# An adaptive-norm attention and mixture-of-experts kernel: stacks of its own for each batch, rows in strides, both batches' projections first

## The edit

Each batch has its own pair of stacks: the first batch's lie in the storage of `hT`, which the experts use later, the second's in `qst` and `kst`. The loaded w1 moves from `hT` to the second half of `pT`, so the first exponentials of that half wait for its split. A stack's group now takes every sixth row instead of 16 adjacent ones. Both batches' norms, projections and transfers come ahead of the first maxima; the second batch's transfers no longer wait for the first batch's scores, and stand in the queue ahead of the first minus-maxima. The low halves of w1 are taken on GpSimd instead of VectorE, during the maxima; the memsets on GpSimd are reordered. TensorE gets 6 and 8 filler matmuls (`fill`) whose results nobody reads.

```diff
-        w1 = hT[:, :, :, :].rearrange("p r f t -> p (r f t)").rearrange("p (e f) -> p e f", e=E)
+        w1 = pT[:, 1, :, :, :].rearrange("p h k t -> p (h k t)").rearrange("p (e f) -> p e f", e=E)
+        first_stacks = hT[:, :, :, :].rearrange("p r f t -> p (r f t)").bitcast(BF16).rearrange("p (i h t) -> p i h t", i=2, h=H0)
+        QST, KST = (first_stacks[:, 0, :, :], qst[:, :, :]), (first_stacks[:, 1, :, :], kst[:, :, :])
...
# sync
-                        sp.dma_start(dst[g * DH0:(g + 1) * DH0, :, :], parts[:, b, which, part, :]).then_inc(s[loaded], 16)
+                        sp.dma_start(dst[g:STACK:PARTS, :, :], parts[:, b, which, part, :]).then_inc(s[loaded], 16)
...
-            for high in (True, False):
-                stack(0, 0, high)
-                stack(0, 1, high)
-            for n in range(3):
+            for b in range(B):
+                for high in (True, False):
+                    stack(b, 0, high)
+                    stack(b, 1, high)
+            for n in range(2):
                 minus_max(n)
             sp.dma_start(w2[:, :, :, :], a["w2"]).then_inc(s["ld_moe"], 16)
-            sp.wait_ge(s["sT_ps"], HALVES * H0 * 2)
-            for high in (True, False):
-                stack(1, 0, high)
-                stack(1, 1, high)
+            minus_max(2)
...
# gpsimd
+            pool.memset(KST[0][STACK:STACK + 3, 0:GROUP, :], 1.0).then_inc(s["kones"], 1)
...
+            pool.wait_ge(s["xs_ok"], B)
+            pool.memset(KST[0][STACK:STACK + 3, GROUP:H0, :], 1.0).then_inc(s["kones"], 1)
...
-            pool.memset(kst[STACK:STACK + 3, :, :], 1.0).then_inc(s["kones"], 1)
+            for c in range(E // 2):
+                if c % 2 == 0:
+                    pool.wait_ge(s["smax_red"], c * GROUP + 1)
+                if c == 2:
+                    pool.wait_ge(s["nparts_ok"], 1)
+                pool.wait_ge(s["w1_high"], c + 1)
+                high, low, whole = (t[:, 2 * c:2 * c + 2, :].rearrange("p e f -> p (e f)") for t in (w1h, w1l, w1))
+                pool.tensor_tensor(low, whole, high.bitcast(F32), ALU.subtract).then_inc(s["w1_ok"], 1)
+            pool.wait_ge(s["w1_ok"], E // 2)
+            pool.wait_ge(s["nparts_ok"], 2)
+            pool.memset(KST[1][STACK:STACK + 3, :, :], 1.0).then_inc(s["kones"], 1)
...
# tensor
+            def fill(bank, count):
+
+                for _ in range(count):
+                    mm(PB[:, bank, 0:P], ones[:, :], ones[:, :], start=True, stop=True)
...
+            pe.wait_ge(s["sdem_ok"], 1)
+            fill(SMALL, 6)
             spread_std(0)
+            spread_std(1)
             pe.wait_ge(s["xn_ok"], 1)
             pe.wait_ge(s["std_ok"], B)
             project(0, "q", 0)
             project(0, "k", 1)
             pe.wait_ge(s["sdemk_ok"], 1)
+            pe.wait_ge(s["yc_ok"], B)
+            pe.wait_ge(s["xn_ok"], B)
+            project(1, "q", 5)
+            project(1, "k", 7)
             project(0, "v", 2)
-            spread_std(1)
+            project(1, "v", 6)
+            fill(SMALL, 8)
...
             for h in range(GROUP + 1):
                 max_scores(0, h)
-                project(1, "qk"[h // NT], (5, 7)[h // NT], (h % NT,))
...
-            project(1, "v", 6)
             attn_out(0)
...
# scalar: probs
+                    if u == 0 and hh == 2 * GROUP:
+                        act.wait_ge(s["w1_ok"], E // 2)
...
             scale_shift(0)
+            scale_shift(1)
             round_w1(0)
-            round_w1(1)
             heads(0, 0, 0)
             heads(0, 1, 1)
-            round_w1(2)
-            round_w1(3)
-            scale_shift(1)
             heads(1, 0, 5)
+            heads(1, 1, 7)
+            for c in range(1, E // 2):
+                round_w1(c)
+            load_table(ACT.Exp)
             max_rows(0)
-            load_table(ACT.Exp)
-            heads(1, 1, 7)
...
# vector
             std_diag(0)
+            std_diag(1)
             scale_norm(0)
+            scale_norm(1)
+            second_weights()
             low_parts(0, 0, 0)
             low_parts(0, 1, 1)
-            std_diag(1)
-            second_weights()
-            scale_norm(1)
+            low_parts(1, 0, 5)
+            low_parts(1, 1, 7)
             value_tiles(0, 2)
-            for c in range(E // 2):
-                split_w1(c)
+            value_tiles(1, 6)
             row_max(0, range(0, GROUP))
             minus_max(0)
             row_max(0, range(GROUP, H0))
             minus_max(1)
-            low_parts(1, 0, 5)
-            row_max(1, range(0, 6))
-            low_parts(1, 1, 7)
-            row_max(1, range(6, H0))
+            row_max(1)
```

More of the change, by code:

```diff
@@ L152, in build @@
         diag = pT[:, 0, 0:B, :, 0:P]
-        sqw = pT[:, 1, 0, 0:3, 0:D]
-        w1 = hT[:, :, :, :].rearrange("p r f t -> p (r f t)").rearrange("p (e f) -> p e f", e=E)
+        sqw = pT[:, 0, B, 0:3, 0:D]
+        w1 = pT[:, 1, :, :, :].rearrange("p h k t -> p (h k t)").rearrange("p (e f) -> p e f", e=E)
+        first_stacks = hT[:, :, :, :].rearrange("p r f t -> p (r f t)").bitcast(BF16).rearrange("p (i h t) -> p i h t", i=2, h=H0)
+        QST, KST = (first_stacks[:, 0, :, :], qst[:, :, :]), (first_stacks[:, 1, :, :], kst[:, :, :])
         x1T = y
@@ L261, in stack @@
             def stack(b, which, high):
-                dst, order, ready, loaded = ((qst, Q_PARTS, "qhi_ok" if high else "qparts_ok", f"qst_ld{b}"),
-                                             (kst, K_PARTS, "khi_ok" if high else "kparts_ok", f"kst_ld{b}"))[which]
+                dst, order, ready, loaded = ((QST[b], Q_PARTS, "qhi_ok" if high else "qparts_ok", f"qst_ld{b}"),
+                                             (KST[b], K_PARTS, "khi_ok" if high else "kparts_ok", f"kst_ld{b}"))[which]
                 sp.wait_ge(s[ready], b + 1)
@@ L275, in minus_max @@
                 for i in range(TU):
-                    sp.dma_start(qst[STACK:STACK + 3, heads, queries(u, i)], nmT[i * rows:(i + 1) * rows, n % 2, :]).then_inc(s[f"nm_ld{n}"], 16)
+                    sp.dma_start(QST[u // HALVES][STACK:STACK + 3, heads, queries(u, i)], nmT[i * rows:(i + 1) * rows, n % 2, :]).then_inc(s[f"nm_ld{n}"], 16)
             def store(u):
@@ L304, in _ @@
             pool.memset(eps_col[:, 1:2], 1e-5).then_inc(s["const_ok"], 1)
+            pool.memset(vaug[:, :, :, :], 0.0).then_inc(s["vaug_zero"], 1)
+            pool.wait_ge(s["vaug_zero"], 1)
+            pool.memset(vaug[:, :, :, DH0:DH0 + 1], 1.0).then_inc(s["vaug_ok"], 1)
+            pool.wait_ge(s["vaug_ok"], 1)
+            pool.memset(KST[0][STACK:STACK + 3, 0:GROUP, :], 1.0).then_inc(s["kones"], 1)
+            pool.wait_ge(s["kones"], 1)
             pool.wait_ge(s["ld_early"], 16)
@@ L308, in _ @@
             pool.tensor_tensor(sqw, w, w, ALU.mult).then_inc(s["sqw_ok"], 1)
-            pool.memset(vaug[:, :, :, :], 0.0).then_inc(s["vaug_zero"], 1)
-            pool.wait_ge(s["vaug_zero"], 1)
-            pool.memset(vaug[:, :, :, DH0:DH0 + 1], 1.0).then_inc(s["vaug_ok"], 1)
+            pool.wait_ge(s["sqw_ok"], 1)
+            pool.wait_ge(s["xs_ok"], B)
+            pool.memset(KST[0][STACK:STACK + 3, GROUP:H0, :], 1.0).then_inc(s["kones"], 1)
+            pool.wait_ge(s["kones"], 2)
             for b in range(B):
@@ L318, in _ @@
             pool.wait_ge(s["xy_ok"], B)
-            pool.memset(kst[STACK:STACK + 3, :, :], 1.0).then_inc(s["kones"], 1)
+            for c in range(E // 2):
[9 more added lines that the diff above has]
+            pool.memset(KST[1][STACK:STACK + 3, :, :], 1.0).then_inc(s["kones"], 1)
+            pool.wait_ge(s["kones"], 3)
             def add_scaled(u, e):
@@ L422, in max_scores @@
                         pe.wait_ge(s["smax_red"], n - 1)
-                    mm(PB[:, MAXB + n % 2, :], qst[0:STACK, h, queries(u, i)], kst[0:STACK, h, :],
+                    mm(PB[:, MAXB + n % 2, :], QST[u // HALVES][0:STACK, h, queries(u, i)], KST[u // HALVES][0:STACK, h, :],
                        start=True, stop=True).then_inc(s["smax_ps"], 1)
@@ L440, in prob_scores @@
                         kt = 2 * half + j
-                        last = mm(PB[:, PROBB + n % 2, j * UT:(j + 1) * UT], kst[0:STACK + 3, h, kt * P:(kt + 1) * P],
-                                  qst[0:STACK + 3, h, queries(u)], start=True, stop=True)
+                        last = mm(PB[:, PROBB + n % 2, j * UT:(j + 1) * UT], KST[u // HALVES][0:STACK + 3, h, kt * P:(kt + 1) * P],
+                                  QST[u // HALVES][0:STACK + 3, h, queries(u)], start=True, stop=True)
                     last.then_inc(s["sT_ps"], 1)
@@ L563, in _ @@
             PAUSE = (2,) + (2 * RING - 1,) * (U - 1)
-            pe.wait_ge(s["kones"], 1)
+            pe.wait_ge(s["kones"], 2)
             pe.wait_ge(s["qst_ld0"], 16 * PARTS)
             pe.wait_ge(s["kst_ld0"], 16 * PARTS)
-            pe.wait_ge(s["xn_ok"], B)
-            pe.wait_ge(s["yc_ok"], B)
             for h in range(GROUP + 1):
```

(4 more changed lines are left out.)

## What the kernel has to compute

```python
# x: (2, 512, 128)
y = clip((x * styles) @ weight.T * dcoefs + bias)            # modulated linear
xn = layernorm(y) * norm_w + norm_b
for e in range(4):                                           # block e of 128 tokens uses m = 128 >> e inputs
    q, k, v = (xn[..., :m] @ w[:, :m].T + b for w, b in ...) 
attn = softmax(q @ k.T * 128 ** -0.5) @ v                    # 8 heads
x1 = x + y + pad(attn[..., :m] @ o_w[:m, :m] + o_b[:m])
kx = modulated_linear(x1)                                    # keys = queries = values
x2 = modulated_linear(softmax(kx @ kx.T / 8 ** 0.5) @ kx)    # 16 heads, within a token
out = x1 + sum_e combine[e] * (gelu(x2 @ W1[e] + b1[e]) @ W2[e] + b2[e])   # top 2 of 8 experts
```

## Where the time went without the edit

| | |
|---|---|
| time, median of 3 | 275.97 us |
| profiled execution, its own time | 273.74 us |
| its span | 272.0 us |
| PE busy | 229.0 us (84%) |
| PEld busy | 174.5 us (64%) |
| DVE busy | 173.9 us (64%) |
| ACT busy | 138.6 us (51%) |
| POOL busy | 29.3 us (11%) |
| granted TensorE clock, mean | 0.862 |

### Profiler output for the unedited kernel

One profiled execution on the slowest core, in us unless ns is written; L12 is line 12 of the kernel. 1 busy time (PEld: TensorE's weight loads), 2 busy tenths in 40 slices (PEclk: granted clock), 3 DMA queues, 4 the chain that ended last, 5 costly groups with the idle time before them and its releaser, 6 DMA issues.

```text
span 272.0 us, 4161 instructions
## 1 busy us (share of the span) xinstructions
PE 229.0 (84%) x1609; PEld 174.5 (64%) x1609; DVE 173.9 (64%) x345; ACT 138.6 (51%) x291; POOL 29.3 (11%) x27
## 2 busy tenths in 40 slices
PE   3967609999887945999789999978999989999995
PEld 3455504444441324778557977955799879889995
DVE  2543886889667953879695288769718669550112
ACT  1224310367238232445867845587786865565540
POOL 3450000000032000030000260000023400000000
PEclk9985555559965685699999999999999999999999
DMA  6900990000061791000000000000000000000000
GB/s 177 374 0 15 126 90 2 2 1 0 2 243 69 99 118 17 0 0 4 1 2 0 2 0 19 5 0 2 0 0 4 19 2 0 2 20 2 0 0 22
DMA packets 5745, 9.83 MB, mean 36 GB/s; under 512 B 790, under 2 KB 4958, under 8 KB 5470
## 3 DMA queue, kind: packets, MB, share of 16 engines
q1 hardware_dynamic: 5726, 9.56, 17.1%
HBM read 5.84 MB, written 0.52 MB: 23 GB/s over the span
## 4 chain that ended last, share of the span: by engine, by line
PE 55%; DVE 19%; ACT 10%; DMA 7%; SPq 4%; issue 3%; POOL 1%; DVEq 0%; ACTq 0%
PE PB L557 16%; PE PB L423 7%; PE PB L537 5%; DVE nmax L973 4%; PE PB L404 4%; PE PB L539 4%; PE PB L538 4%; ACT hT L820 4%; SPq L268 4%; DVE weighted L1058 3%; DMA qst<-parts 3%; DVE weighted L1045 3%; DMA kst<-parts 3%; PE PB L441 3%; ACT pT L752 2%
## 5 line engine op out<-in xcount | busy, mean ns | idle before, releaser
L820 ACT ACTIVATE hT<-PB,early_in 128x256 f32<-128x256 f32 x128 | 50.9, 473 | 30.8 <-PE PB L539 30.6
L557 PE MATMUL PB<-w,hT 128*128 128x128 f32 x512 | 63.1, 276 | 0.2 <-ACT hT L820 0.2
L557 PEld LDWEIGHTS PB<-w,hT 128*128 128x128 f32 x512 | 60.2, 192 | 0.8 <-ACT hT L820 0.4
L973 DVE TENSOR_REDUCE nmax<-PB 128x1 f32<-128x512 f32 x64 | 40.6, 684 | 11.0 <-PE PB L423 10.6
L537 PE MATMUL PB<-x2h,w1h 128*128 128x256 f32 x128 | 41.8, 327 | 2.1 <-ACT hT L820 1.7
L752 ACT ACTIVATE pT<-PB 128x512 f32<-128x512 f32 x64 | 35.1, 595 | 12.1 <-PE PB L441 11.6
L423 PE MATMUL PB<-kst,qst 96*128 96x512 bf16 x64 | 27.2, 489 | 14.4 <-DMA kst<-parts 8.2
L538 PE MATMUL PB<-x2l,w1h 128*128 128x256 f32 x128 | 36.4, 285 | 0.0
L539 PE MATMUL PB<-x2h,w1l 128*128 128x256 f32 x128 | 36.4, 284 | 0.0
L1115 DVE SCALAR_TENSOR_TENSOR xT<-PB,comb,xT 128x128 f32<-128x128 f32 x48 | 14.6, 345 | 30.4 <-PE PB L557 30.2
L441 PE MATMUL PB<-qst,kst 99*128 99x256 bf16 x128 | 27.1, 330 | 7.2 <-ACT pT L752 7.0
(11 more groups left out here) (135 smaller groups left out, 261.2 us busy)
## 6 DMA issues: line engine op xcount, KB each, us to landing
hT<-in_w SPq DMA_DIRECT2D x1, 2048.0 KB, 10.7
w<-in_w SPq DMA_DIRECT2D x1, 2048.0 KB
qst<-parts SPq DMA_DIRECT2D x12, 128.0 KB, 5.1
kst<-parts SPq DMA_DIRECT2D x12, 128.0 KB, 6.5
late_in<-in_late SPq DMA_DIRECT2D x1, 718.0 KB, 6.7
xT<-in_xT SPq DMA_DIRECT2D x2, 256.0 KB, 4.3
out<-xT SPq DMA_DIRECT2D x4, 128.0 KB, 1.8
early_in<-in_early SPq DMA_DIRECT2D x1, 278.5 KB, 3.1
```

What stands on the lines that cost most here:

```text
L557: last = mm(PB[:, OUTB[e], t * P:(t + 1) * P], hT[:, k % RING, f, t * P:(t + 1) * P], w2[:, e, f, :], start=(f == 0), stop=(f == FT - 1))
L820: go(hT[:, k % RING, f, :], PB[:, HIDB + f // 2, (f % 2) * UT:(f % 2 + 1) * UT], ACT.Gelu_apprx_tanh, bias=early_in[:, EARLY["b1"]][:, e * ...
L973: v_.tensor_reduce(nmax[:, u, i, h:h + 1], PB[:, MAXB + n % 2, :], AX.X, ALU.max, negate=True).then_inc(s["smax_red"], 1)
```

## On the chip

The edit saved 4.4% of the run time.

The changed kernel took 262.85 us (median of 4 runs, 262.40 to 264.88) beside 275.44 us of the kernel before (median of 4): a ratio of 0.956, interval 0.949 to 0.964, so 12.6 us faster. The profiled execution took 262.57 us with a span of 260.6 us (272.0 before). The time lies inside the predicted range and 5 us above the predicted 258.

What follows compares the result with a forecast made beforehand. Up to the first expert block TensorE was taken to wait for the bf16 stacks, with savings there reaching the end. 7.5 + 3 + 3 + 4 = 17.5 us, from 275.97 to about 258 us, range 250 to 267.

Steps and rivals of the forecast that it cites:

- The first batch's stacks: Up to the first maximum at 41.27 us: memset moved, faster projections, landing 7.94 to about 4 us; together about 7.5 us.
- The first unit's maxima: Eight heads' row maxima, about 10.5 us, with batch-1 projections and low parts gone from between them: 3 us saved.
- Unit 1 and its value projection: In unit 1 and its value projection, 3 us more saved with batch-1 projections and low parts gone.
- The second batch's stacks: Ahead of the third unit's first maximum: stacks land long before use, removing 4.12 us of idle; counted as 4 us.
- The splits and the second memset on GpSimd: GpSimd's splits of w1 and its second memset end before anyone needs them; no time was counted for them.
- The way to slower: Strides halve stack rate, second batch's transfers delay first minus-max, first probabilities slip 56 to 75 us: about 287 us; slower 0.04.

## Review

### Why the prediction was right, and where it missed

The main cause is as forecast: before the first expert block TensorE waited for the bf16 stacks, 8.21 us ahead of the first scores and 4.12 us ahead of the third unit's, and in the changed kernel it waits for no stack at either place. Two parts of the change bring this, the rows and the order of work. A transfer into 16 adjacent rows landed 3.4 to 8.5 us after its issue in the kernel before; into every sixth row, 2.3 to 2.5 us. That line alone, in the kernel before, took 275.06 to 270.14 us. The order alone (all else of the change, with the rows left adjacent) took it to 266.94. Both took 262.85 (beside 275.44 in its own comparison).

The parts of the gain look as if they simply added, 5 and 8 to 12.6; stage by stage they do not. Up to the first keys taken, where VectorE reads the second layer's first keys, the strides alone gained 0.7 us, the order alone 2.2, and both 8.8. With the strides alone the first scores started 6.5 us earlier, but VectorE's 4.6 us of w1 splits, which before lay inside the wait for the stacks, now stood ahead of the first maximum, and 2.1 us more were lost where the granted clock was 0.56 in place of 0.80. With the order alone the stacks still landed 8.60 us after their last issue, and the first minus-maximum 5.36 us after its own. So the splits were a limit beside the transfers, but not all of the rest: with the splits put back on VectorE (in the changed kernel without its eight fillers) the first keys came 2.5 us later, and the whole took 2.8 us more by the ratios, 3.7 by the medians. What else makes both together worth 5.9 us more up to the first keys than the two alone was not taken apart. In the following stretch, up to the gate scores ahead of the first expert matmul, the strides gained 3.5 us, the order 4.4 and both 3.4: the second batch's wait is removed by either.

Point by point:

- *The first batch's stacks, 7.5 us forecast.* 6.7 came: first scores at 34.57 us in place of 41.27. The stacks themselves were complete 9.9 us earlier, at about 31.2 us for 41.07. `std_diag` without the memset beside it took 0.88 us, and the projections began 2.7 us earlier (19.28 for 21.98), where 2 were forecast. They ran faster at first, with the granted clock at 1.00 where it had been 0.50: the first four projections took 6.71 us, where the first two had taken 5.27. That the filler ahead of them kept the clock there, no run tried. From their start to the first batch's last issue 1.6 us were gained, where 2 were forecast. The landing fell from 7.94 us to 2.4, where about 4 was forecast, a gain of 5.5 us. Then TensorE was not free: the six projections, 11.89 us of the chain, ended just as the stacks were complete, and behind them stood eight filler matmuls, 3.56 us, which the forecast put at nothing. Taking these eight out brought 260.01 us. So 6.7 lies near 7.5 in part by luck, a larger gain less a cost that was left out. One of the reasons given was not so: the rounding of w1 had not held the first high parts back in the kernel before. ScalarE stood idle 0.86 us ahead of them, until TensorE had finished the projection:

```profile
24.69 0.69 ACT L735 ACTIVATE parts<-PB,early_in 128x512 bf16<-128x512 f32 x1 [0.86 <-PE PB L404]
```

- *The first unit's maxima, 3 us.* 3.4 came (11.6 us from first scores to first probability scores, for 15.0): VectorE, busy 10.29 of the 11.60 us, paces them.
- *Unit 1 and its value projection, 3 us.* This step failed; it gave minus 1.4 us. The forecast took VectorE's low parts between the maxima of unit 1 to stand on the path. No piece of them is in the chain of the kernel before. In both kernels TensorE at its lower clock of 1.2 GHz set the pace of the first part of the stage, 0.85 us for each pair of score matmuls and 0.85 us for each four probability matmuls in turn; the first low part ran beside these, the second beside the matmuls of the values. In the changed kernel the clock returned to 2.4 GHz only near 55 us, 9 us into the stage, where before it returned some 6 us into it; the stage's granted clock was 0.75 (0.81 before), and it took 17.6 us (16.2 before). With every score of the first unit done twice the clock stood at 1.00 throughout, and the stage took 15.8 us: the clock explains 1.8 us, and even at full clock there are not 3 us to be had against before. The forecast counted the clock in such gaps as a possible gain; here it was the loss. The value projection (1.47 us) did leave the next stretch, but that stretch took 6.2 us as before, with the clock at 0.61 in place of 0.80.
- *The second batch's stacks, 4 us.* 3.4 came. But neither the early issue nor the storage of their own is needed for it: with the second batch's transfers put back behind the first batch's last score, the time was 263.45 us, the same, and with the strided rows alone, in the one pair of stacks of the kernel before, this stretch gained 3.5 us. Transfers that land in 2.4 us are in time even when issued late.
- *The splits and the second memset on GpSimd end before anyone needs them.* So it was: nothing in the chain waits for them, and eight row maxima took 5.46 us beside the splits on GpSimd as well as with the splits on VectorE ahead of them (both without the eight fillers).
- *The way to slower*, strides that halve the stacks' rate, did not come about: the rows made the rate higher. The danger that it rested on is real with adjacent rows: there the first minus-maximum of 3 KB took 5.36 us behind the second batch's stacks. Its price was loose: a slip from 56 to 75 us is 19, while 287 us is 11 above the time before.

So the sum of 17.5 us came out at 12.1 up to the gate scores (12.6 by the medians). The missing 5.4 are the 3 us of unit 1 and its projection, the 1.4 us that this stage lost besides, 0.8 at the first scores and 0.6 at the second batch's stacks, less the 0.4 by which the first maxima gained more.

Why the rows matter can be read from the transfer rates. With adjacent rows the stacks moved mostly at 110 to 123 GB/s with the DMA engines' share at about 1.0; with every sixth row at about 204 GB/s with a share of 0.75, and there the issues set the pace (128 KB each 0.64 us are 205 GB/s). The Trainium skill ("SBUF — State Buffer", section "Door 1: The DMA port swizzle") says that a transfer's rate follows the number of memory ports that its partitions reach, and puts 16 adjacent partitions on 4 of 16 ports, about 109 GB/s. The trace comes near that, with 110 to 123 GB/s; that it is the ports and nothing else was not tried separately.

### What to carry to other kernels

When small transfers into a few partitions stand on the path, look at their rate and landing as well as at their order: a stride in the destination rows, undone by the same stride in the other operand, cost nothing here and was worth 5 us alone. When two engines finish their preparations side by side, taking one wait away shows the other, so price the pair and not the parts. Before an instruction is counted as removed from the path, see which engine paces the alternation around it: VectorE's 3.7 us of low parts between maxima ran beside TensorE's matmuls, and with them gone the stage was not shorter. What they would have cost with the clock the same, no run separates.

### What the runs showed of the hardware that was not expected

TensorE's clock fell while the engine showed no idle time. In the changed kernel, from 19 us on, it ran projections in f32 of 128 columns back to back:

```profile
19.00:22.00 3.00, 2.72 (x15) 2.12 (x16) 2.89 (x5) 2.47 (x4) 0.00 (x0) 1.00 0.02 5
22.00:25.00 3.00, 3.00 (x16) 2.17 (x15) 2.86 (x7) 1.37 (x2) 0.00 (x0) 0.87 0.52 136
25.00:28.00 3.00, 3.00 (x11) 2.33 (x12) 2.90 (x6) 1.97 (x3) 0.00 (x0) 0.50 0.76 206
```

Busy 3.00 of 3.00 us, and the granted clock goes from 1.00 to 0.50 (1.2 GHz). With every score of the first unit done twice it stayed at 1.00 from 38 to 42 us, with 2.72 us of 4.00 busy. A busy row is no promise of the higher level.

The other was the memset. Beside a GpSimd memset from 14.16 to 17.67 us, `std_diag`'s four multiplies of a 128 x 128 tile took 2.81 us, and 0.88 us with no memset beside them. They were not all slower; durations in ns are the shortest, median and longest:

```profile
L943 DVE TENSOR_SCALAR pT<-late_in,rstdt x4: 268/1250/2358, 15.4 to 17.9; 128x128 f32<-128x128 f32 x4
```

The first began at 15.39 us and took 2.36, so it ended at 17.75, right behind the memset; the last two, which began after the memset's end, took 0.27 us each. The Trainium skill ("SBUF — State Buffer", section "Who interferes with whom") says that VectorE in a two-port mode and GpSimd exclude each other for a whole instruction; the trace agrees in that the first multiplies ended only when the memset had, and no run here shows the mode itself.
